# Memory attention of a four-stage block: weights gated on GpSimd, scores ahead of the weights' turn, mix with the context moving

**Profiler page.** The page is one execution under the profiler, slowest core; times in us unless marked ns, Lnnn a source line. Parts: engine busy times, 40 slices in busy tenths (PEclk is TensorE's granted clock), DMA queues, the critical chain, the costliest instruction groups (busy, mean ns, idle before and its releaser), DMA issues. The chain is left out here.

```text
span 3240.8 us, 79022 instructions
## 1 busy us (share of the span) xinstructions
PE 2910.9 (90%) x29357; PEld 1956.8 (60%) x29357; DVE 1979.3 (61%) x5699; ACT 1652.0 (51%) x2579; POOL 713.8 (22%) x818
## 2 busy tenths in 40 slices
PE   4689969984999996899999999999999999999977
PEld 3466646662666664466666666666666666666645
DVE  3477888863445355555666656565666656565758
ACT  2455535532334343355555555555655555555567
POOL 0001001110001000432323223232323323232227
PEclk7899989986999997999999999999999999999989
DMA  2555534522010002635445453535445453535321
GB/s 64 193 197 197 195 145 184 212 76 94 13 49 28 28 29 72 156 79 128 113 113 128 107 134 89 135 98 125 116 113 128 105 136 86 135 101 123 84 66 42
DMA packets 116975, 357.99 MB, mean 110 GB/s; under 512 B 12019, under 2 KB 43647, under 8 KB 108287
## 3 DMA queue, kind: packets, MB, share of 16 engines
q1 hardware_dynamic: 116734, 354.34, 38.7%
HBM read 143.80 MB, written 68.55 MB: 66 GB/s over the span
## 5 line engine op out<-in xcount | busy, mean ns | idle before, releaser
L1636 DVE TENSOR_REDUCE block_max<-front 100x1 f32<-100x512 f32 (+1 forms) x1536 | 960.6, 653 | 684.3 <-PE front L1406 680.3
L1564 ACT ACTIVATE probs<-hs 128x800 f32<-128x800 f32 (+1 forms) x768 | 619.9, 837 | 100.4 <-PE hs L1442 98.5
L1406 PE MATMUL front<-k_stack,hq_stack 96*100 96x512 bf16 (+1 forms) x1536 | 511.2, 377 | 20.4 <-DVE block_max L1636 13.9
L1613 POOL TENSOR_TENSOR k_rest<-k_rest,k_parts 128x512 f32<-128x512 f32 (+1 forms) x192 | 211.3, 1101 | 1171.8 <-ACT k_parts L1545 1170.9
L1442 PEld LDWEIGHTS hs<-hq_stack,k_stack 99*128 99x128 bf16 x6144 | 356.0, 98 | 104.7 <-ACT probs L1564 12.5
L1442 PE MATMUL hs<-hq_stack,k_stack 99*128 99x100 bf16 x6144 | 404.3, 207 | 3.3 <-ACT probs L1564 2.1
L1394 PE MATMUL front<-wvT,hctxT 128*128 128x256 f32 x1536 | 383.4, 393 | 4.6 <-ACT k_rest L1543 3.2
L1389 PE MATMUL front<-hctxT,wkT 128*128 128x512 f32 (+1 forms) x768 | 355.9, 587 | 20.0 <-DMA hctxT<-context_turned 15.9
L1458 PE MATMUL hacc<-probs,values 128*17 128x100 f32 x12288 | 345.9, 251 | 6.1 <-ACT probs L1564 5.6
L1549 ACT ACTIVATE values<-front 128x512 f32<-128x512 f32 x192 | 114.5, 597 | 462.5 <-PE front L1394 462.5
L1458 PEld LDWEIGHTS hacc<-probs,values 128*17 128x17 f32 x12288 | 247.2, 97 | 164.6 <-issue 136.3
(11 more groups left out here) (269 smaller groups left out, 3341.0 us busy)
## 6 DMA issues: line engine op xcount, KB each, us to landing
k_stack<-k_parts SPq DMA_DIRECT2D x384, 361.0 KB, 7.0
context_turned<-ctxT SPq DMA_DIRECT2D x32, 1444.0 KB, 6.7
hctxT<-context_turned SPq DMA_DIRECT2D x32, 1444.0 KB, 11.2
ctx<-in_ctx_dram SPq DMA_DIRECT2D x32, 1408.0 KB
mask<-in_mask_BxSxS_ff_dram SPq DMA_DIRECT2D x32, 564.1 KB
q_stacks<-q_stackT SPq DMA_DIRECT2D x32, 300.0 KB, 2.6
hq_stack<-q_stacks SPq DMA_DIRECT2D x64, 150.0 KB, 2.2
W<-in_L_ffn_w_dram SPq DMA_DIRECT2D x4, 1024.0 KB
```

What stands on the lines that cost most here:

```text
L1406: last = pe.matmul(r[0:S, 0:m], QS[u][0:STACK, h, :], KS[u][0:STACK, h, c:c + m], start=True, stop=not masked)
L1564: act.activation(pr[v % PRS][0:WIDTH[j], :, :], sc[v % 2][0:WIDTH[j], :, 0:HQ * S], ACT.Exp).then_inc(e_done, 1)
L1613: pool.tensor_tensor(rest, rest, kparts[:, 0, k, c:c + z], ALU.subtract).then_inc(mid_done, 1)
L1636: dve.tensor_reduce(bmax[:, h, n:n + 1], r[0:S, 0:BLOCKS[n][1]], AX.X, ALU.max).then_inc(free[i % RING], 1)
```

**Starting point.**

| what | value |
|---|---|
| median of three runs | 3248.4 us (3242.45 to 3249.33) |
| the profiled execution: its own time, its span | 3242.62 us, 3240.8 us |
| granted TensorE clock, mean over the span | 0.96 |
| window 500 to 600 us of the span: PE, DVE, ACT, POOL busy | 92.15, 80.97, 51.96, 12.02 us of 100 |
| the same window: granted clock | 1.00 |
| POOL TENSOR_SCALAR y_rows, 100x256, mean of 32 | 957 ns |
| ACT activation mask (L591), 100x1444, mean | 1399 ns |
| ACT oT (L609), ACT y_rows (L616), mean | 338 ns, 379 ns |

**Computes.**

```python
# B, S, D = 32, 100, 256; ctx_2048 is (32, 1444, 256); clip_k = 54
def _L0_xattn_ref(x, W_qkv, W_o, beta_q, beta_k, gate, log_tau, K_mem, V_mem, clip_k):
    Q = (x @ W_qkv.T)[..., :D]
    scores = coef * jnp.einsum('bsd,bnd->bsn', Q, K_mem)
    scores = scores - jnp.max(scores, axis=-1, keepdims=True)
    thr = jax.lax.top_k(scores, clip_k)[0][..., -1:]
    scores = jnp.where(scores < thr, -jnp.inf, scores)
    att = jax.nn.softmax(scores, axis=-1)
    out = jnp.einsum('bsn,bnd->bsd', att, V_mem)
    return out @ W_o.T

x = x + _L0_xattn_ref(_layernorm(x), ..., ctx_2048, ctx_2048, 54)   # the stage that the change touches
x = x + _L0_ffn_ref(_layernorm(x), ...)
x = x + _L1_xattn_ref(_layernorm(x), ctx_2048, mask, ...)
x = x + _L1_ffn_ref(_layernorm(x), ...)
```

**Patch.** VectorE no longer gates the exponentials. It copies the 54th value into `cut`, and GpSimd compares the scores with it (`kept`, a bf16 view of `work`) and multiplies the exponentials by the result. In TensorE's turn the scores come ahead of the weights' turn. The mix has the turned weights stationary and the context with a column of ones as the moving side (257 columns), so the row sum comes out as column 256. The mixed rows are then turned by TensorE and copied (`turn_mixed`, `copy_turned_mixed`) ahead of the projection; both come in the next-but-one turn's context. On ScalarE the scores' copy comes ahead of the exponentials.

```diff
-    C = [g.sb(f"ctx{u}", [P, CHUNKS, D]) for u in range(CS)]
+    C = [g.sb(f"ctx{u}", [P, CHUNKS, D + 1]) for u in range(CS)]
...
+    kept = work[:].bitcast(BF16)[:, 0:L]
...
         def _(pool):
+            def weigh(b, u):
+                pool.wait_ge(chain, (b + 1) * LINKS)
+                stand_alone(pool, g.passed)
+                pool.wait_ge(att_ready, b + 1)
+                stand_alone(pool, g.passed)
+                pool.tensor_scalar(kept, sc[u][:], cut[u][:, 0:1], None, ALU.is_ge).then_inc(gated, 1)
+                pool.wait_ge(exp_done, b + 2)
+                pool.wait_ge(gated, b + CS + 1)
+                pool.tensor_tensor(att[:], kept, att[:], ALU.mult).then_inc(att_ready, 1)
...
+            for u in range(CS):
+                pool.memset(C[u][:, :, D:D + 1], 1.0).then_inc(gated, 1)
...
-            with pool.Fori(2, PAIRS) as i:
+            with pool.Fori(1, PAIRS - 2) as i:
                 for u in range(2):
-                    pool.wait_ge(s_full, i * 2 + u - 1)
-                    copy_queries(i, u)
-                    residual(i * 2 + u - 4, u)
+                    b = i * 2 + u
+                    weigh(b, u)
+                    pool.wait_ge(s_full, b + 2)
+                    copy_queries(b + 3, 1 - u)
+                    residual(b - 2, u)
...
         def _(pe):
-                    if finish is not None and n == 1:
+                    if finish is not None and n == 3:
+                        turn_mixed(finish)
+                    if finish is not None and n == 5:
                         project(finish)
...
             def mix(b, u):
-                pe.wait_ge(at_free, (b + 1) * AT + 2)
-                for k in range(KC):
-                    for j in range(CHUNKS):
-                        last = pe.matmul(ov[:, k * P:k * P + S], C[u][0:WIDTH[j], j, k * P:(k + 1) * P], attT[0:WIDTH[j], j, :],
-                                         start=(j == 0), stop=(j == CHUNKS - 1))
-                last.then_inc(pv_full, 1)
+                pe.wait_ge(at_free, (b + 1) * TURNS + 2)
+                for j in range(CHUNKS):
+                    last = pe.matmul(ov[0:S, 0:D + 1], attT[0:WIDTH[j], j, :], C[u][0:WIDTH[j], j, :],
+                                     start=(j == 0), stop=(j == CHUNKS - 1))
+                last.then_inc(pv_full, 1)
+
+            def turn_mixed(b):
+                pe.wait_ge(o_ready, b + 1)
+                pe.wait_ge(at_free, (b + 1) * TURNS + 1)
                 for k in range(KC):
+                    last = pe.transpose(at[0][:, k * S:(k + 1) * S], mixed[:, k * P:(k + 1) * P], t["ident"][0:S, 0:S])
+                last.then_inc(at_full, 1)
...
                 turn_context(b + 1, i + (u + 2) // CS, (u + 2) % CS, None if first else b - 2)
-                turn_weights(b - 1, u)
-
                 pe.wait_ge(sb_full, b + 1)
+                pe.wait_ge(chain, (b - 1) * LINKS + SEARCH + 3)
                 scores(b + 1, (u + 2) % CS)
+                turn_weights(b - 1)
                 mix(b - 1, u)
                 short_rows(b)
...
         def _(act):
             def turn(b, i, u, again=True):
-                copy_context(b + 1)
-                if again is not None:
-                    copy_y(b - 2, u, again)
-
-                copy_weights(b - 1, 1 - u)
+                copy_context(b + 1, False, None if again is None else b - 2, u, again)
+                copy_weights(b - 1)
+                copy_scores(b + 1, 1 - u)
                 exps(b, u)
-                copy_scores(b + 1, 1 - u)
                 copy_mix(b - 1)
                 look(b, i, u)
...
         def _(dve):
+            def keep_cut(u):
+                ch.put(dve.tensor_copy(cut[u][:], top[:, CLIP_K - 1:CLIP_K]))
...
-                dve.reciprocal(rinv[u][:], esum[u][:]).then_inc(rinv_done, 1)
+                dve.reciprocal(rinv[u][:], mixed[:, D:D + 1]).then_inc(rinv_done, 1)
...
-                dve.wait_ge(exp_done, b + 1)
-
-                dve.scalar_tensor_tensor(out=att[:], in0=sc[u][:], scalar=top[:, CLIP_K - 1:CLIP_K], in1=att[:],
-                                         op0=ALU.is_ge, op1=ALU.mult, accum_out=esum[u][:]).then_inc(att_ready, 1)
+                ch.n = n + SEARCH + 1
```

More of the change, by code:

```diff
@@ L135, in prepare_weights @@
     copied, rows_in, dve_chain, act_done = g.sem("wt_copied"), g.sem("rows_in"), g.sem("prep_chain"), g.sem("prep_act")
-    pool_chain, own_rows = g.sem("prep_pool"), g.sem("row_copied")
+    pool_chain = g.sem("prep_pool")
     with nc.Block() as block:
@@ L217, in _ @@
                 act.wait_ge(row_done, i + 1)
-                act.activation(t[f"{n}_row"][:], steps_row[n][0:S, 0, :], ACT.Copy).then_inc(own_rows, 1)
+                act.activation(t[f"{n}_row"][:], steps_row[n][0:S, 0, :], ACT.Copy)
         @block.tensor
@@ L361, in load_context @@
 def load_context(eng, tile, ctx, b, sem):
-    eng.dma_start(tile[:, 0:RUN, :], ctx[b, 0:RUN * P, :].rearrange("(p j) d -> p j d", p=P)).then_inc(sem, 16)
-    eng.dma_start(tile[0:REST, RUN, :], ctx[b, RUN * P:L, :]).then_inc(sem, 16)
+    eng.dma_start(tile[:, 0:RUN, 0:D], ctx[b, 0:RUN * P, :].rearrange("(p j) d -> p j d", p=P)).then_inc(sem, 16)
+    eng.dma_start(tile[0:REST, RUN, 0:D], ctx[b, RUN * P:L, :]).then_inc(sem, 16)
 def memory_attention(g, t, w, ct_dram):
@@ L389, in memory_attention @@
     nmax = g.sb("nmax", [S, 1])
-    esum = [g.sb(f"esum{u}", [S, 1]) for u in range(2)]
+    cut = [g.sb(f"cut{u}", [S, 1]) for u in range(2)]
+    mixed = g.sb("mixed_rows", [S, D + 1])
+    kept = work[:].bitcast(BF16)[:, 0:L]
     rinv = [g.sb(f"rinv{u}", [S, 1]) for u in range(2)]
@@ L397, in memory_attention @@
     ov = g.ps("ov", [P, BANK])
-    y = ov[0:S, D:2 * D]
-    short_sum = at[0][0:1, BANK - 1:BANK]
+    y = at[0][0:S, D:2 * D]
+    short_sum = sp_[0:1, len(BLOCKS) * BANK - 1:len(BLOCKS) * BANK]
     c_in = [g.sem(f"c_in{u}") for u in range(CS)]
@@ L405, in memory_attention @@
     tr_full, tr_free = [g.sem(f"ctr_full{r}") for r in range(2)], [g.sem(f"ctr_free{r}") for r in range(2)]
-    chain, nmax_ready, exp_done, att_ready = g.sem("topk_chain"), g.sem("nmax_ready"), g.sem("exp_done"), g.sem("att_ready")
-    at_full, at_free, pv_full, oT_ready = g.sem("at_full"), g.sem("at_free"), g.sem("pv_full"), g.sem("oT_ready")
+    chain, nmax_ready, gated = g.sem("topk_chain"), g.sem("nmax_ready"), g.sem("scores_gated")
+    exp_done, att_ready = g.sem("exp_done"), g.sem("att_ready")
+    at_full, at_free, pv_full, o_ready = g.sem("at_full"), g.sem("at_free"), g.sem("pv_full"), g.sem("mixed_ready")
     y_full, y_done, added, rinv_done = g.sem("y_full"), g.sem("y_done"), g.sem("scaled_added"), g.sem("rinv_done")
@@ L412, in memory_attention @@
     AT = CHUNKS // 4
+    TURNS = AT + 1
+    SEARCH = 2 * ROUNDS - 1
+    LINKS = 1 + SEARCH + 1 + 1 + SEARCH + 1
     with nc.Block() as block:
@@ L452, in _, with copy_queries @@
         def _(pool):
-            def copy_queries(i, u):
-                pool.tensor_copy(qb[u][:], t["QT"][:, :, bass.ds((i * 2 + u) * S, S)]).then_inc(qb_full, 1)
+            def copy_queries(b, u):
+                pool.tensor_copy(qb[u][:], t["QT"][:, :, bass.ds(b * S, S)]).then_inc(qb_full, 1)
+            def weigh(b, u):
[7 more added lines that the diff above has]
+                pool.tensor_tensor(att[:], kept, att[:], ALU.mult).then_inc(att_ready, 1)
             def residual(b, u):
@@ L457, in residual @@
                 stand_alone(pool, g.passed)
-                pool.wait_ge(rinv_done, b + 1)
+                pool.wait_ge(rinv_done, b + 2)
                 stand_alone(pool, g.passed)
@@ L462, in residual @@
                 pool.tensor_tensor(t["X"][:, b, :], yb[u][:], t["X"][:, b, :], ALU.add).then_inc(added, 1)
+            for u in range(CS):
+                pool.memset(C[u][:, :, D:D + 1], 1.0).then_inc(gated, 1)
             for u in range(2):
[L465 to L468, removed]
-            with pool.Fori(2, PAIRS) as i:
-                for u in range(2):
-                    pool.wait_ge(s_full, i * 2 + u - 1)
-                    copy_queries(i, u)
-                    residual(i * 2 + u - 4, u)
-            for b in range(B - 4, B):
+                copy_queries(u, u)
+            pool.wait_ge(s_full, 1)
+            copy_queries(2, 0)
+            pool.sem_inc(att_ready, 1)
+            for b in range(2):
+                weigh(b, b)
+                pool.wait_ge(s_full, b + 2)
+                copy_queries(b + 3, 1 - b)
+            with pool.Fori(1, PAIRS - 2) as i:
+                for u in range(2):
+                    b = i * 2 + u
+                    weigh(b, u)
+                    pool.wait_ge(s_full, b + 2)
+                    copy_queries(b + 3, 1 - u)
+                    residual(b - 2, u)
+            for b in range(B - 4, B):
+                weigh(b, b % 2)
+                if b + 3 < B:
+                    pool.wait_ge(s_full, b + 2)
+                    copy_queries(b + 3, 1 - b % 2)
```

(115 more changed lines are left out.)

**After the run.** New time over old: 1.0172, so slower.

The changed kernel takes 3299.75 us (3296.89 to 3311.82, four runs) beside 3246.35 us of the kernel before (3242.45 to 3249.33, four runs; the table above has three of them); the ratio is 1.0172, with a 95% interval of 1.0144 to 1.0201. It is slower by about 53 us. The profiled execution took 3301.39 us, span 3299.6 us (3240.8 before), mean granted clock 0.955.

A forecast was written before the change was run, and what follows sets the result against it. The prediction took TensorE's round to bound the changed turn, about 19.4 us: 1.4 us more over 31 turns is 43 us, plus some 5 us at the stage's end, giving 3295 us, range 3232 to 3330.

The forecast's parts named there:

- The gate closed VectorE's round, and taking it off shortens the turn only if TensorE's round shrinks too.: Memory attention turn: without the 1.72 us gate VectorE's round falls to about 16.3 us; TensorE's round must shrink too.
- The turn grows by 1.4 us, because TensorE's round does.: Memory attention turn on TensorE: ends about 19.4 us after the previous mix's end, 1.4 us longer than before.
- The scores were put at 6.6 us after the mix's end: TensorE's scores: wait for ScalarE's last context copy, start at about 6.6 us and take 4.9 us, to 11.5.
- The weights with their copies were put at 2.7 us: Weights' turn after the scores: turning and copying, with nothing to hide the copies, takes about 2.7 us, to 14.2.
- The mix was put at 5.2: TensorE's mix: 24 passes of 257 columns at about 0.21 us each, 5.2 us against 6.01 before.
- 31 turns make 43 us, and the end of the stage 5 more.: Memory attention: 1.4 us over 31 turns gives 43 us; the last batch's serial gate on GpSimd some 5 more.
- GpSimd keeps up: Gate on GpSimd: two passes of 3.3 us, or 5.4 and 3.3, from about 1.9, due by 11.5 us.
- The strongest case for a faster kernel, 3196 us,: Memory attention: VectorE's shorter round sets the turn, 31 times 1.7 us less; faster by over 0.2% had chance 0.20.

**Why the prediction was right, and where its terms were off.**

The forecast was 3295 us, from turns that grow by 1.4 us; the kernel took 3299.75 us, from turns that grew by 1.14.

**The main cause.** The scores were put ahead of the turning of the weights, and with that two copies of ScalarE's that had run beneath TensorE's work became waits. In each turn of the changed kernel TensorE stands idle 0.58 us ahead of the scores, for the last context copy, and 0.64 us ahead of the mix, for the last copy of the turned weights. With each of these waits split, so that a piece of the scores or of the mix waits only for its own copy, and nothing else changed, the turn fell from 19.08 to 17.58 us and the time from 3299.75 to 3253.98 us (3246.56 for the kernel before): 46 of the 53 us were gone. The 7 us that are left lie outside these turns, which take 581.57 us together, 583.29 before; in the profiled execution 4.0 of them are at the end of the stage, where the gate on GpSimd is serial. And with the gate on VectorE and the new mix in both, the scores first took 3299.15 us and the weights first 3257.94 us, so the order alone is worth 41 us there. The context's loads aren't the cause: a row of 257 elements in SBUF breaks them into more packets (157934 instead of 116975 in the whole program, for the same 358 MB), but the kernel with the split waits has the same rows and the shortest turn of all. TensorE's turn by its parts, from the starts in the timelines (us):

| part | before | before, scores first | changed | changed, waits split |
|---|---|---|---|---|
| flag, context (and what is projected) | 4.77 | 5.46 | 6.32 | 5.67 |
| scores | 4.84 | 4.90 | 4.89 | 4.93 |
| weights turned, with the wait for their copy | 1.68 | 2.31 | 2.30 | 1.50 |
| mix | 6.01 | 6.04 | 5.57 | 5.48 |
| wait for VectorE's flag | 0.64 | 0 | 0 | 0 |
| turn | 17.94 | 18.71 | 19.08 | 17.58 |

**The gate closed VectorE's round, and taking it off shortens the turn only if TensorE's round shrinks too.** Right. VectorE closed the turn before, by 0.64 us. In the changed kernel its own work from one count of flags to the next takes about 16.4 us (16.3 forecast), and it then waits 2.2 to 2.7 us for TensorE. With the gate put back on VectorE alone the turn stayed 19.08 us and the ratio 1.0173: the 1.72 us that VectorE was relieved of bought nothing.

**The turn grows by 1.4 us, because TensorE's round does.** Right in mechanism and somewhat too high in size: the turn grew by 1.14 us, and TensorE's own round by 1.78, from 17.3 to 19.08, of which 0.64 filled the wait for VectorE. The scores were put at 6.6 us after the mix's end and start at 6.32. The weights with their copies were put at 2.7 us and take 2.30; the trace of before has 2.43 us for them, and nothing in it asked for more. The mix was put at 5.2 and takes 5.57, since a pass of 257 columns starts every 0.23 us and not every 0.21. Its working was loose too: 24 passes at 0.21 us are 5.0, and by columns (5.01 us for 12 passes that move 5776 columns in all) 24 passes of 257 come to an estimate of 5.35. Two terms too high and one too low partly cancelled. The prediction did not split the growth between the order and the new mix. The order alone, put into the kernel before, made the turn 18.71 us and the kernel 3274.11 us (3246.84 beside it), about half of the loss. The new mix adds 0.86 us in the context's part (turned rows, two more copies on ScalarE among the context's) and gives back 0.47 in the mix, 0.37 us net in the whole turn. With the old order and the gate on VectorE, the new mix costs only 0.18 us a turn (3257.94 us, ratio 1.003), and there TensorE has 1.26 us to spare. So these parts don't simply add up: the order costs 0.77 us a turn in the kernel before and 0.96 with the new mix.

**31 turns make 43 us, and the end of the stage 5 more.** The 43.6 us of the trace agree with it, but that is partly luck. 31 times 1.14 is 35.3 us. The first turn took 23.47 us instead of 19.32, and four turns took 20.45 to 20.61 at a granted clock of 0.92, which the kernel before did not have (17.94 to 18.26 in the same places). The end of the stage lost 6.4 us: TensorE waits 4.59 and 5.47 us for GpSimd there, and with the gate back on VectorE it lost 1.2. The start, which was not forecast, lost 2.7 us between the first context transpose and the first count, with the gate back on VectorE too (2.9), and the transpose itself came 2.7 us later; that second part varies from 92.5 to 96.8 us over the seven profiled kernels, and its cause stays open, as does that of 3.4 us in later stages.

**"GpSimd keeps up."** Right. The comparison takes 3.93 us and the product 2.94; both are done 8.6 us after the mix's end, and the weights' turn comes at 11.2. The comparison was put at 3.3 us by the rate of a two-input operation in the kernel before (1158 ns for 512 elements) or 5.4 by that of the scaling of `y_rows` (957 ns for 256), and lies between. With the weights' turn put first again and the gate left on GpSimd, TensorE waited 2.92 us for it in a turn, and the kernel took 3390.38 us. So the new order is the price of the gate's new place: it hides GpSimd and lays ScalarE bare. By the Trainium skill, GPSIMD Engine Reference, section 3.1 Elementwise — side-by-side cycle accounting, a two-input operation over 2048 f32 elements takes 4497 ns on GpSimd, from which 3.2 us for 1444 can be estimated; the trace has 2.94 us, with one input in bf16. By the Trainium skill, GPSIMD Engine Reference, section 4.1 Engine selection, one-input work is "roughly line-rate"; here the comparison, with one SBUF tile as its input and a value for each row, took 3.93 us, longer than the product, and the measurement decides.

**The strongest case for a faster kernel, 3196 us,** had ScalarE's copies running ahead so that VectorE's shorter round set the turn. It would have needed a TensorE round of 16.3 us. It took 19.08, and even with the waits split it is 17.58, so this way was shut by more than the order.

**What to carry to other kernels.**

Before work is reordered on a saturated in-order engine, look at what each piece covers: the weights' turn had no urgency of its own, but it hid a copy behind the context, and the scores hid another behind the weights. If two dependent pieces must stand side by side, let the second wait piece by piece. Taking 1.7 us off the engine that closes a round can be worth at most the slack of the next engine, here the 0.64 us that TensorE waited (reasoned from the timeline; no run moved the gate alone).

**What the runs showed of the hardware.**

The gate on GpSimd did not slow VectorE's maxima beside it: a maximum over 384 elements took 561 ns in both kernels, and the small ones over 30 or 31 scores 174 and 176 ns on average (182 for those over 30 with the gate back on VectorE). By the Trainium skill, SBUF — State Buffer, section Who interferes with whom, a VectorE instruction with at most one SBUF input, outside its two-port modes, does not contend with GpSimd; for these maxima, which read one SBUF tile, the trace agrees.

Idle time on TensorE could cost twice, once as a wait and once by a lower clock, but not in step with its length. With the weights' turn first and the gate on GpSimd, a wait of 2.92 us stood in each turn, and the mean granted clock was 0.92 from 500 to 760 us of the span; turns that take 20.55 us at full clock took up to 23.9. The changed kernel, whose longest waits in a turn are 1.21, 0.58 and 0.64 us, kept the full clock in most turns. With the waits split only the first of these was left, and yet seven turns had 0.91 and took 18.95 us instead of 17.58. In one of those, from 293.7 us of the span, only part of the turn runs at the lower of the two levels: four transposes that take 0.66 us take 0.88, and the projection 1.52 instead of 1.03. What decides between the two levels stays open here.
